# Attention's weight chunks asked for on ScalarE's DMA queue, and VectorE's second dequantisation moved to the end of every unit

## What was changed

The issue of the chunks 4 to 31 moves from SyncE's program, where it stood behind the loads of the next piece of feed-forward weights, to ScalarE's, at the end of each unit behind the high half of the output (`o_hi`), for the next unit. VectorE's `p_dequant(u, 1)` stands at the end of every unit from the third on; before, it stood ahead of `min_k` and `max_k` in units where V is projected (`VT[u]` not empty), and at the end in the others. The first four chunks, and units 0 and 1 of the dequantisation, are as before.

```diff
@@ sync
-                if u == 0:
-                    for ci in SPLIT[1]:
-                        load_chunk(ci)
-                if 1 <= u < NU - 1:
-                    for ci in SPLIT[u + 1]:
-                        load_chunk(ci)
@@ vector
                 divide(u)
-                late = not VT[u]
                 if u < 2:
                     x_lo(u + 2, 4, 8)
-                elif not late:
-                    p_dequant(u, 1)
                 if nu < NU:
                     min_k(nu)
                     max_k(nu)
                 o_lo(u)
-                if late:
+                if u >= 2:
                     p_dequant(u, 1)
@@ scalar
+            def load_chunk(ci):
+                kind, i, c = CHUNKS[ci]
+                scalar.wait_ge(wlo, ci - 1)
+                src = {"q": wq, "k": wk, "v": wv, "o": wo}[kind]
+                scalar.dma_start(out=rw(SG_O + 1024 * (ci % 2), 1024),
+                                 in_=src[i][:, 1024 * c:1024 * c + 1024]
+                                 ).then_inc(wsl[ci % 2], 16)
...
                 o_hi(u)
+                if nu < NU:
+                    for ci in SPLIT[nu]:
+                        load_chunk(ci)
```

## What the kernel has to compute

```python
xn = layernorm(x)                      # x: (8, 2048, 1024)
q, k, v = xn @ Wq.T, xn @ Wk.T, xn @ Wv.T          # 16 heads of 64
qf, kf = softplus(q) + 1e-6, softplus(k) + 1e-6
# causal linear attention, for each head, over t:
kv += kf[t] outer v[t];  z += kf[t]
out[t] = (qf[t] @ kv) / (qf[t] @ z + 1e-6)
s = out @ Wo.T
# feed-forward with 8-bit weights: w = (q - 128) * scale, a scale per 128 rows and column
h = layernorm(xn);  y = silu(h @ w1 + b1);  f = xn + 0.5 * (y @ w2 + b2)
result = x_after_first_layernorm + s * silu(f)
```

## The kernel as it stood

| what | value |
|---|---|
| time, median of 3 runs | 2169.8 us (2168.34 to 2400.66) |
| the profiled execution: its time, and its span | 2166.64 us, 2165.1 us (core 2, the slowest; cores 2142.0 to 2165.1) |
| PE busy, whole span | 2095.3 us (97%) |
| DVE, ACT, POOL busy, whole span | 1069.5, 533.6, 661.1 us |
| PE busy in 100 to 140, 140 to 180 us | 35.84, 34.83 of 40 us |
| PE busy in 180 to 660 us, per 40 us | 38.48 to 39.84 of 40 us |
| PE busy in 660 to 700, 700 to 740, 740 to 780 us | 37.01, 32.52, 34.24 of 40 us |
| DMA engines busy, 660 to 700 and 700 to 740 us | 0.88 and 0.99 of the time |
| ScalarE's cast of a chunk (L1176) idle before, until a load of wq, wo, wv, wk | 19.8 (7 times), 14.5 (4), 12.7 (4), 4.9 us (7) |
| issue to landing, median: wq, wk, wv, wo chunk | 13.3, 13.9, 15.0, 15.0 us |
| issue to landing, median: fq, fs into RW | 11.2, 13.3 us |

### One profiled run, no edit

One profiled execution on the slowest core, in us unless ns is written; L12 is line 12 of the kernel. 1 busy time (PEld: TensorE's weight loads), 2 busy tenths in 40 slices (PEclk: granted clock), 3 DMA queues, 4 the chain that ended last, 5 costly groups with the idle time before them and its releaser, 6 DMA issues.

```text
span 2165.1 us, 32659 instructions; the slowest of 8 cores (2142.0 to 2165.1 us)
## 1 busy us (share of the span) xinstructions
PE 2095.3 (97%) x11294; PEld 1127.0 (52%) x11489; DVE 1069.5 (49%) x1689; ACT 533.6 (25%) x773; POOL 661.1 (31%) x426
## 2 busy tenths in 40 slices
PE   6999999999999799999999999999999999999998
PEld 4666776676676444444444444444444444444443
DVE  6745545555555428135454645444343444444435
ACT  4333334334334213121121111211111112111112
POOL 1136546456456534021122222211112232221113
PEclk9999999999999899999999999999999999999999
DMA  7269778778788974443334253325323434322153
GB/s 210 56 170 243 205 179 220 197 183 226 187 215 214 245 233 154 154 104 115 117 105 154 69 170 93 113 102 170 127 83 110 139 112 151 115 95 98 54 180 127
DMA packets 99840, 324.30 MB, mean 150 GB/s; under 512 B 9520, under 2 KB 16992, under 8 KB 98656
## 3 DMA queue, kind: packets, MB, share of 16 engines
q1 hardware_dynamic: 95072, 313.81, 50.0%
q10 hardware_dynamic: 4608, 8.39, 1.0%
HBM read 236.15 MB, written 86.01 MB: 149 GB/s over the span
## 4 chain that ended last, share of the span: by engine, by line
PE 85%; DMA 7%; issue 2%; DVE 2%; POOL 1%; ACT 1%; SPq 1%; DVEq 1%; POOLq 0%; ACTq 0%
PE PS L1411 20%; PE PS L1416 20%; PE PS L1412 20%; PE PS L1410 19%; PE PS L1526 2%; PE PS L1481 1%; DMA RH<-r_sc 1%; DMA RW<-wv 1%; DMA h_sc<-RX 1%; PE PS L1522 1%; PE PS L1503 1%; DMA RW<-fs 1%; DMA w_sc<-RH 1%; POOL RH L711 1%; PE PS L1489 1%
## 5 line engine op out<-in xcount | busy, mean ns | idle before, releaser
L750 POOL TENSOR_TENSOR RW<-RW 128x512 bf16<-128x512 f32 x128 | 156.0, 1221 | 866.8 <-ACT RW L1382 866.8
L1086 DVE TENSOR_TENSOR RX<-PS,RX 128x512 f32<-128x512 f32 x352 | 241.8, 690 | 350.6 <-PE PS L1412 348.0
L1410 PE MATMUL PS<-RW,RX 128*128 128x512 bf16 x1005 | 380.9, 379 | 2.9 <-DVE RX L1086 1.6
L1412 PE MATMUL PS<-RW,RX 128*128 128x512 bf16 x999 | 378.6, 379 | 1.3
L1411 PE MATMUL PS<-RW,RX 128*128 128x512 bf16 x999 | 378.6, 379 | 1.0
L1416 PE MATMUL PS<-RX,RW 128*128 128x512 bf16 x1489 | 339.3, 380 | 2.1
L1412 PE MATMUL PS<-RH,RW 128*128 128x512 bf16 x883 | 334.7, 379 | 0.7
L1411 PE MATMUL PS<-RH,RW 128*128 128x512 bf16 x882 | 334.3, 379 | 1.0
L1410 PE MATMUL PS<-RH,RW 128*128 128x512 bf16 x877 | 332.4, 379 | 1.7 <-ACT RH L1253 1.0
L1376 ACT ACTIVATE RW<-RW,b1s 128x512 f32<-128x512 f32 x128 | 92.4, 722 | 939.3 <-DVE RW L1106 939.3
L1106 DVE TENSOR_TENSOR RW<-PS,RW 128x512 f32<-128x512 f32 x224 | 154.7, 690 | 176.6 <-PE PS L1412 170.1
(11 more groups left out here) (130 smaller groups left out, 2361.7 us busy)
## 6 DMA issues: line engine op xcount, KB each, us to landing
RW<-w_sc SPq DMA_DIRECT2D x32, 1792.0 KB, 11.3
RX<-w_sc SPq DMA_DIRECT2D x32, 1024.0 KB, 6.6
RW<-fq SPq DMA_DIRECT2D x47, 512.0 KB, 11.2
RW<-fs SPq DMA_DIRECT2D x47, 512.0 KB, 13.3
w_sc<-RH SPq DMA_DIRECT2D x20, 896.0 KB, 5.4
w_sc<-RW SPq DMA_DIRECT2D x12, 896.0 KB, 6.6
w_sc<-RH SPq DMA_DIRECT2D x20, 512.0 KB, 4.9
RH<-fq SPq DMA_DIRECT2D x17, 512.0 KB, 8.3
```

The source lines that it names most:

```text
L750: gpsimd.tensor_tensor(WB[:, y + 512:y + 1024], rw(YT_O + 512 * q, 512), WB[:, y:y + 512], ALU.subtract).then_inc(yop, 1)
L1086: vector.tensor_tensor(z, src, z, ALU.add).then_inc(zev, 1)
L1410: tensor.matmul(out, lh, rh_, start=start, stop=False)
L1412: return tensor.matmul(out, ll, rh_, start=False, stop=stop)
```

## A guess before measuring

TensorE was taken as the bound; 8 us, half of its 15.3 us of waits for K's maximum, less 3 us for later weights, gave about 5 us faster: 2165 us, range 2148 to 2184 us.

## Timing with the edit

The kernel needs nearly the same time, 0.37% less.

The change makes the kernel faster by less than half a per cent: 2158.97 us against 2166.84 us (medians of 8 runs each), the ratio of the runs is 0.9963, with a 95% interval from 0.9951 to 0.9976, so 5 to 11 us. On a second chip it took 2156.75 us against the 2162.36 us of the kernel before beside it, ratio 0.9967 with an interval from 0.9942 to 0.9991.

The account below looks back on a forecast made before the run.

Parts of the forecast that it names:

- What bounds it: Whole kernel: TensorE bounds it, busy over 38 of every 40 us between 180 and 660 us; only its idle time can return.
- half of the 15.3 us of waits for K's maximum: TensorE's 7 waits for K's maximum, 15.3 us in all: the change gives back half, 8 us.
- 3 us for weights that land later: Feed-forward weights landing later: one wait of the dequantisation's kind, 3 us, taken off the gain.
- In most units the moved dequantisation costs nothing; it costs where its scales land late: Dequantisation ahead of K's minimum: free in most units, as K's minimum still waits for the projection, 24 times, 35.2 us.
- The late scales: Dequantisation waiting for scales: 10.3 us in 2 waits, longest 7.3; at the unit's end these no longer hold K's maximum.
- The chunks land about when they do now: Chunks asked for on ScalarE's queue: request 3.3 us later, no longer behind feed-forward weights, landing about when they do now.
- Those weights land a little later: Feed-forward weights on SyncE's queue: they land a little later, since they share the engines with the chunks.
- The way to a slower kernel: Two queues delay weights or chunks 4 us in some 11 units; TensorE waits 44 us: 2214 us; over 2% slower 0.05.

## Review

### Why the prediction was right, and which of its steps were not

**The main cause.** What is shown beyond doubt is a gain of 3 us from VectorE's order. In three units, u = 11, 19 and 27, no V tile is projected behind the outputs, so K's projection ends early; there the second dequantisation (1.85 us in the one timed, 1.22 us where it now stands) held up K's minimum while K's projection was ready. Behind K's maximum it holds up nothing, and TensorE's wait ahead of the next scores falls from 1.3 to 0.3 us each time, on every core. All kernels that moved it there had 0.9 to 1.2 us of such waits between 200 and 680 us on their slowest core; the kernel before and the one that moved only the chunks had 3.9 and 4.0 us. With the move in these three units and u = 2 alone, the units 4 to 28 took 498.3 us, as with the move in every unit, against 501.3 us before.

The second part lies between units 2 and 4 and is smaller than it looks. Before, TensorE waited 1.6 us ahead of unit 3 and 2.7 us ahead of unit 4, means over the cores. The first wait goes with the dequantisation's place (0.0 us wherever it was moved in u = 2, 1.4 to 1.8 us wherever it was not). The second goes with the V chunks: 3.8 and 4.2 us with the dequantisation moved and the chunks left in SyncE's queue, 1.2 us with the chunks alone, 0.7 and 1.5 us with both. But with both, TensorE also waited 1.5 and 2.2 us there for the division, which it did not before, so that of 4.3 us of waits 2.2 us were left in one execution and 3.7 us in the other.

By the slowest core, the dequantisation alone was 3.8 us faster, the chunks alone 2.9 us, both 5.2 us, with uncertainties of 0.6 to 0.9 us; by the mean over the cores it was 4.4, 1.6 and 3.2 us, with 0.7 to 1.2 us. In the first comparison both gave 7.9 us by the medians, on another chip. So the chunks' queue brings something by itself, and it is not shown that the whole change gains more than VectorE's order alone.

**What bounds it: right.** TensorE was said to be the bound, and its idle time in the units to be all that could come back. Core 2, the slowest before, lost 8.1 us of waits for K's maximum (15.3 to 7.2 us), and the mean core 5.6 us (11.6 to 5.9 us).

**The size of the gain: right on the balance, and in part by luck.** The forecast gave the change half of the 15.3 us of waits for K's maximum, 8 us, with no reason for the half, and took off 3 us for weights that land later, for 5 us. On core 2 the two terms came out at 8.1 us, and at 2.5 us in waits for the division (7.3 to 9.8 us). Over the eight cores they were 5.6 and 4.2 us, 1.4 us in all. The measured gain was 7.9 us by the medians, with an interval of 5 to 11, and 5.6 us by the medians on another chip. On core 2 about 4 us of the 10.5 us of span belong, by the same estimate, to the granted clock, which the sum left out. The 3 us that are sure came from units in which the forecast put the moved dequantisation's cost at nothing.

**"In most units the moved dequantisation costs nothing; it costs where its scales land late": the second half was wrong.** It read one row that held 24 waits of K's minimum for the projection, 35.2 us in all, and one typical unit, where 1.79 us were to spare. The wait is missing in the units where nothing is to spare, and a sum over the others can't show them. There the dequantisation cost 1.0 us each with its scales landed long before: on core 0 those of the unit timed had landed over 10 us before it began. This is most of what is kept. The late scales were put at 10.3 us in 2 waits, of which only the first was a wait of the dequantisation that the change moves:

```profile
150.00 1.23 DVE L850 SCALAR_TENSOR_TENSOR RW<-RW 128x1024 f32<-128x1024 int32 x1 [3.02 <-DMA RW<-fs]
749.44 2.94 DVE L850 SCALAR_TENSOR_TENSOR RW<-RW 128x1024 f32<-128x1024 int32 x1 [7.32 <-DMA RW<-fs]
```

(core 2 before). The second is the first dequantisation of the last unit, ahead of the division, which stands where it stood. What late scales cost the moved one is the 1.6 us ahead of unit 3, and with the dequantisation alone or in four units alone that saving came back as a longer wait a unit later.

**"The chunks land about when they do now": wrong where it counted.** The forecast worked out a request 3.3 us later, and the same landing. The V chunks of unit 3 were asked for 6 us later in the unit, and landed 13.0 and 15.8 us after the request in place of 21.4 and 22.5 (means over the cores). Counted from the low half of unit 2 they landed 2.1 and 0.6 us earlier, and in a second execution of the same kernel 4.3 and 3.0 us earlier. Before, they stood behind 2 MB of feed-forward weights in one queue. ScalarE's idle time ahead of the two casts, with K's softplus behind them, went from 8.5 us to 6.2 us on core 0; over the cores it was 7.2 us before, 7.1 and 4.2 us in the two executions of the whole change, and 5.7 us with the chunks alone.

**"Those weights land a little later": right, with its price.** In unit 3 the scales of the first dequantisation landed 19.1 us after their request, against 15.3 us before (means over the cores). On core 0 the first dequantisation of unit 3 went from no wait to a wait of 5.32 us for its scales, and the turning behind it waited 3.5 us. Over the cores that is 1.5 to 2.2 us of waiting in units 3 and 4 with both changes, and 0.0 with either one alone.

The Trainium skill, in "DMA: Bandwidth & Descriptors", section "Rules for kernel authors", says that spreading DMAs over SP and ACT for bandwidth "Doesn't help", since all run on the same 16 engines and interleave. The traces agree for the last units, where the DMA engines were busy 0.97 and 0.96 of the time with Wo's chunks on one queue or the other and the kernel took the same time. The Trainium skill, in "DMA: Bandwidth & Descriptors", section "Queues, rings and completion order", says that each engine takes packets from the queues it has work for in turn. That is in line with the V chunks landing earlier and the scales later once they stood in two queues.

**The way to a slower kernel did not come.** It put 4 us on each of some 11 units with chunks; the kernel has 14, with two chunks in each. From unit 4 to unit 28 the whole change took 499.7 and 498.8 us against 501.3. The second scales of a piece took 13.4 and 11.0 us to land there, against 11.8 before (means), and from unit 5 on the dequantisation behind them began at least 6.6 us after they had landed, the first dequantisation at least 1.4 us after its own. What the forecast feared, the first dequantisation holding the division, came only where there is no such slack: in units 3 and 4, at 1.5 to 2.2 us, and in the last units, where TensorE waited for the division before as well (4.2 us before, 6.2 and 4.2 us with the whole change, means over the cores).

**What stays open.** The gain of the parts on the slowest core, 3.8 and 2.9 us, is 1.5 us more than that of the whole, on different chips, and a kernel that moved the dequantisation in u = 2, 11, 19 and 27 alone was only 1.5 us faster; scatter between chips and executions is as large as these differences. Where the chunks' 2.9 us arise was read from the waits of units 3 and 4 in one execution and not isolated further; nor was it found why the slowest core gains more than the mean. The last three units took 52.0 to 56.5 us over the cores in the seven executions with a change and 54.7 us before, which hides anything under 2 us there.

### What to carry to other kernels

A row of waits says where an engine had time to spare, summed over the units that had it; the units that matter are those missing from its count, so ask for the timeline of each kind of unit before calling a step free. An instruction that nothing waits for soon belongs behind those that release the bounding engine, and the gain can be checked in the gap ahead of the one that was held up: from none to some. Where two late arrivals stand a unit apart, curing one only lets the other show, so judge the pair by the stretch that holds both.

### What the runs showed of the hardware

The granted clock follows the waits. From 680 to 760 us, where TensorE waited most (12.3 us on the changed kernel's slowest core), its mean was 0.91 there, a mean of the two levels 2.4 and 1.2 GHz, against 1.00 in the stretches from 200 to 660 us, where it hardly waited. In the kernel before, core 5 waited 0.9 us from 680 to 760 us and had 1.00 there, core 2 waited 14.1 us and had 0.91. This stage, with DMA engines busy 0.97, also does most to set which core is the slowest: with one program and the same amount of data core 5 took 2142.0 us and core 2 2165.1 us, and of these 23.1 us the last three units make 14.4 us (47.1 and 61.5 us). Asking for the same bytes on a second queue, 6 us later in the unit, changed which load was late: from request to landing the two V chunks took 8.4 and 6.7 us less (21.4 to 13.0, 22.5 to 15.8), the scales of the first dequantisation in unit 3 3.8 us more (15.3 to 19.1), without changing the 324.30 MB moved or the mean of 150 GB/s.
